# Reordering the steps of a graph-GRU kernel and the work ahead of its first step

### What is the reference?

```python
A = adj * alpha[0] + eye
d = A.sum(axis=2) ** -0.5
x = layernorm(x + relu((d[:, :, None] * A * d[:, None, :]) @ x @ W.T + b))

A = (adj != 0)
h = x
for l in range(5):
    m = h @ weight[l]
    agg = einsum('bij,bid->bjd', A, m)
    gi, gh = agg @ w_ih.T + b_ih, h @ w_hh.T + b_hh
    r = sigmoid(i_r + h_r); z = sigmoid(i_z + h_z)
    n = tanh(i_n + r * h_n)
    h = (1 - z) * n + z * h
x = layernorm(x + h * nodemask[..., None])
```

### What does the change do?

In the loop, VectorE makes the candidate's sum of step n ahead of the state sum of step n-1; statistics go to other places, and the low half of the state (`half[..., 1, :]`) is made behind the reset product instead of at the start of the slot. ScalarE makes the high half of step n+2 behind the reset gate, where it made that of n+3 at the slot's end, and scales the first layer's state one slot later. GpSimd forms the first layer's state behind the differences of step n-1 instead of ahead of them. Ahead of the loop, ScalarE makes the second half of `xd` for octet 0, linear and convolution alternate by halves, and the aggregation and message weights of step 0 come ahead of the second half of octet 1's convolution and of its residual.

```diff
--- before.py
+++ after.py
@@ -222,6 +222,7 @@
         deg_done = sem("deg_done")
         d_inv_done = sem("d_inv_done")
         adj01_done = sem("adj01_done")
+        xd_half_done = [sem(f"xd_half_done{i}") for i in range(2)]
         xd_done = sem("xd_done")
         adjT_mm = sem("adjT_mm")
         normT_done = sem("normT_done")
@@ -407,7 +408,10 @@
 
             def convolve(o, parts):
                 for b, e in parts:
-                    wait(pe, xd_done, quads(o, e))
+                    if o == 0:
+                        pe.wait_ge(xd_half_done[b // QUAD], 1)
+                    else:
+                        wait(pe, xd_done, quads(o - 1, e))
                     wait(pe, normT_done, quads(o, e))
                     wait_tile("conv", o, e)
                     for i in range(b, e):
@@ -448,17 +452,20 @@
             pe.wait_ge(ident_set, 2)
             turn_adj(0, HALVES)
             turn_misc()
-            convolve(0, HALVES)
+            convolve(0, HALVES[:1])
             pe.wait_ge(misc_set, 1)
-            linear(0, HALVES)
+            linear(0, HALVES[:1])
+            convolve(0, HALVES[1:])
             turn_top()
+            linear(0, HALVES[1:])
             turn_adj(1, HALVES)
             turn_weights()
-            convolve(1, HALVES)
-            linear(1, HALVES)
+            convolve(1, HALVES[:1])
             pe.wait_ge(turned_set, 3)
             aggregate(0)
             message_weights()
+            convolve(1, HALVES[1:])
+            linear(1, HALVES)
             turn_adj(2, HALVES)
 
             for n in range(LAST_SLOT + 1):
@@ -536,6 +543,14 @@
                     act.wait_ge(msg_mm, l + 1)
                     nc.scalar.activation(msg_hi[:, l, :], bank[:, cols(i, i + GATES)], ACT.Copy).then_inc(msg_hi_set, 1)
 
+            def spread_part(o, b, e):
+                wait(act, d_inv_done, quads(o, e))
+                wait_x(act, o, b, e)
+                for i in range(b, e):
+                    last = nc.scalar.activation(xd[:, cols(i)], x1_of(o)[:, cols(i)], ACT.Copy,
+                                                scale=d_inv[:, o % TINY, i:i + 1])
+                last.then_inc(xd_half_done[b // QUAD], 1)
+
             def take_conv(o, parts):
                 for b, e in parts:
                     wait(act, conv_mm, quads(o, e))
@@ -587,20 +602,26 @@
                     nc.scalar.activation(nat[:, s % 2, 0, cols(b, e)], x1_of(o)[:, cols(b, e)], ACT.Copy,
                                          scale=MESSAGE_SCALE).then_inc(nat0_hi_done, (e - b) // QUAD)
 
+            spread_part(0, *HALVES[1])
             take_conv(0, HALVES)
             for b, e in HALVES:
                 normed(norms[0], norm_sems[0], 0, b, e).then_inc(x1_done, 1)
                 first_hi(0, ((b, e),))
-            take_conv(1, HALVES)
             turn_weights()
+            take_conv(1, HALVES[:1])
             agg_hi_part(0)
             message_weights()
+            take_conv(1, HALVES[1:])
             first_norm(1)
             first_hi(1, HALVES)
             act.wait_ge(biases_set, 1)
             act.wait_ge(unscale_set, 1)
 
             for n in range(LAST_SLOT + 1):
+                s = n - 1
+                if is_first_layer(s):
+                    wait(act, h0_sum_done, octet_of(s) + 1)
+                    nc.scalar.activation(h_of(s), h_of(s), ACT.Copy, scale=1.0 / MESSAGE_SCALE).then_inc(h0_done, 1)
                 if is_step(n - 1):
                     wait(act, cand_done, n)
                     wait(act, h_done, n - 2)
@@ -618,6 +639,13 @@
                 if n < 2:
                     take_conv(n + 2, HALVES)
 
+                s = n + 2
+                if is_later_layer(s):
+                    wait(act, z_mm, s - OCTETS + 1)
+                    wait(act, h_done, s - OCTETS + 1)
+                    nc.scalar.activation(half[:, s % OCTETS, 0, :], h_of(s), ACT.Copy,
+                                         scale=MESSAGE_SCALE).then_inc(half_hi_done, 1)
+
                 layernorms(n, 0)
                 if is_step(n + 1):
                     agg_hi_part(n + 1)
@@ -629,21 +657,10 @@
                     nc.scalar.activation(z_gate[:, n % 2, :], ps_rz[:], ACT.Sigmoid, bias=bias_rz[:, 1:2],
                                          scale=unscale[:, 1:2]).then_inc(z_done, 1)
 
-                if is_first_layer(n):
-                    wait(act, h0_sum_done, octet_of(n) + 1)
-                    nc.scalar.activation(h_of(n), h_of(n), ACT.Copy, scale=1.0 / MESSAGE_SCALE).then_inc(h0_done, 1)
-
                 if n < 2:
                     first_norm(n + 2)
                 if is_first_layer(n + 2):
                     first_hi(n + 2, WHOLE)
-
-                s = n + 3
-                if is_later_layer(s):
-                    wait(act, z_mm, s - OCTETS + 1)
-                    wait(act, h_done, s - OCTETS + 1)
-                    nc.scalar.activation(half[:, s % OCTETS, 0, :], h_of(s), ACT.Copy,
-                                         scale=MESSAGE_SCALE).then_inc(half_hi_done, 1)
 
         @block.vector
         def _(dve):
@@ -788,17 +805,18 @@
                 first_sum(0, b, e)
                 first_statistics(0, b, e)
             scale_weights()
+            first_lo(0, HALVES[:1])
             degree(1, HALVES)
+            first_lo(0, HALVES[1:])
             add_loops(1, HALVES)
-            first_lo(0, HALVES)
             state_weights()
             pattern(1)
+            agg_lo_part(0)
+            message_weights()
             for b, e in HALVES:
                 residual(1, b, e)
                 first_sum(1, b, e)
                 first_statistics(1, b, e)
-            agg_lo_part(0)
-            message_weights()
             degree(2, HALVES)
             add_loops(2, HALVES)
             pattern(2)
@@ -808,13 +826,6 @@
                 s = n + 1
                 if is_first_layer(s):
                     first_lo(s, WHOLE)
-                s = n + 2
-                if is_later_layer(s):
-                    wait(dve, half_hi_done, pairs(s))
-                    nc.vector.scalar_tensor_tensor(half[:, s % OCTETS, 1, :], h_of(s), MESSAGE_SCALE,
-                                                   half[:, s % OCTETS, 0, :], ALU.mult, ALU.subtract)\
-                        .then_inc(half_lo_done, 1)
-
                 for o in hT_at(n - 1):
                     wait(dve, hT_mm, o + 1)
                     for b in range(BATCH):
@@ -826,6 +837,11 @@
                     residual(o, 0, BATCH)
                 for o in adjT_at(n - 1):
                     add_loops(o, WHOLE)
+                for o in adjT_at(n - 4):
+                    first_statistics(o, 0, BATCH)
+                for o in hT_at(n - 2):
+                    wait(dve, w_done, quads(o))
+                    statistics(norms[1], norm_sems[1], o, 0, BATCH)
                 for o in adjT_at(n + 2):
                     degree(o, WHOLE)
 
@@ -835,6 +851,13 @@
                     wait(dve, n_done, n)
                     nc.vector.scalar_tensor_tensor(cand[:], ps_n[:], bias_hn[:], r_gate[:], ALU.add, ALU.mult)\
                         .then_inc(rh_done, 1)
+
+                s = n + 2
+                if is_later_layer(s):
+                    wait(dve, half_hi_done, pairs(s))
+                    nc.vector.scalar_tensor_tensor(half[:, s % OCTETS, 1, :], h_of(s), MESSAGE_SCALE,
+                                                   half[:, s % OCTETS, 0, :], ALU.mult, ALU.subtract)\
+                        .then_inc(half_lo_done, 1)
 
                 if n < 2:
                     for b, e in HALVES:
@@ -848,24 +871,18 @@
                 if is_step(n + 1):
                     agg_lo_part(n + 1)
 
+                if n < 2:
+                    for b, e in HALVES:
+                        first_statistics(n + 2, b, e)
+                if is_step(n):
+                    wait(dve, rh_done, n + 1)
+                    wait(dve, in_mm, n + 1)
+                    nc.vector.tensor_tensor(cand[:], ps_n[:], cand[:], ALU.add).then_inc(cand_done, 1)
+
                 s = n - 1
                 if is_step(s):
                     wait(dve, zdiff_done, s + 1)
                     nc.vector.tensor_tensor(h_of(s), n_gate[:, s % 2, :], diff[:], ALU.add).then_inc(h_done, 1)
-
-                if n < 2:
-                    for b, e in HALVES:
-                        first_statistics(n + 2, b, e)
-                for o in adjT_at(n - 4):
-                    first_statistics(o, 0, BATCH)
-                for o in hT_at(n - 2):
-                    wait(dve, w_done, quads(o))
-                    statistics(norms[1], norm_sems[1], o, 0, BATCH)
-
-                if is_step(n):
-                    wait(dve, rh_done, n + 1)
-                    wait(dve, in_mm, n + 1)
-                    nc.vector.tensor_tensor(cand[:], ps_n[:], cand[:], ALU.add).then_inc(cand_done, 1)
 
                 if n == 0:
                     degree(3, HALVES)
@@ -904,7 +921,8 @@
```

(19 more changed lines are left out.)

### Where does the old version spend its time?

The page is one execution under the profiler, slowest core; times in us unless marked ns, Lnnn a source line. Parts: engine busy times, 40 slices in busy tenths (PEclk is TensorE's granted clock), DMA queues, the critical chain, the costliest instruction groups (busy, mean ns, idle before and its releaser), DMA issues. The chain is left out here.

```text
span 933.1 us, 13585 instructions
## 1 busy us (share of the span) xinstructions
PE 826.1 (89%) x4953; PEld 456.2 (49%) x4953; DVE 688.5 (74%) x888; ACT 584.8 (63%) x705; POOL 578.6 (62%) x448
## 2 busy tenths in 40 slices
PE   4877999989998789999998789999999789999960
PEld 3644555545554355555554345555555344445430
DVE  5765877878787678778788768787778766676663
ACT  2464655756657775657657776756666786666635
POOL 4466755666558775755657875757547766555454
PEclk9697999999999999999999999999999999999995
DMA  8210634433232645342233355243212335333203
GB/s 219 69 30 16 130 53 91 65 89 52 46 74 41 135 91 124 59 91 46 52 67 64 65 133 140 47 91 68 46 24 46 67 91 114 58 56 68 46 0 90
DMA packets 218461, 68.90 MB, mean 74 GB/s; under 512 B 167446, under 2 KB 218396, under 8 KB 218396
## 3 DMA queue, kind: packets, MB, share of 16 engines
q1 hardware_dynamic: 216352, 67.12, 35.2%
q10 hardware_dynamic: 2044, 0.92, 0.4%
HBM read 17.70 MB, written 8.39 MB: 28 GB/s over the span
## 5 line engine op out<-in xcount | busy, mean ns | idle before, releaser
L954 POOL TENSOR_TENSOR diff<-h,n_gate 128x1024 f32<-128x1024 f32 x80 | 190.3, 2378 | 204.2 <-ACT n_gate L607 204.2
L957 POOL TENSOR_TENSOR diff<-diff,z_gate 128x1024 f32<-128x1024 f32 x80 | 189.7, 2372 | 6.3
L836 DVE SCALAR_TENSOR_TENSOR cand<-ps_n,bias_hn,r_gate 128x1024 f32<-128x1024 f32 x80 | 102.6, 1282 | 92.7 <-PE ps_n L390 69.5
L854 DVE TENSOR_TENSOR h<-n_gate,diff 128x1024 f32<-128x1024 f32 x80 | 99.6, 1245 | 77.2 <-POOL diff L957 77.2
L629 ACT ACTIVATE z_gate<-ps_rz,bias_rz,unscale 128x1024 f32<-128x1024 f32 x80 | 96.3, 1204 | 83.3 <-PE ps_rz L390 81.5
L607 ACT ACTIVATE n_gate<-cand,miscT,unscale 128x1024 f32<-128x1024 f32 x80 | 99.2, 1240 | 56.7 <-DVE cand L868 56.4
L549 ACT ACTIVATE x<-x,shift,rstd 128x128 f32<-128x128 f32 x256 | 106.9, 484 | 26.1 <-POOL shift L924 26.1
L777 DVE SCALAR_TENSOR_TENSOR agg_lo<-ps_agg,agg_hi 128x1024 f16<-128x1024 f32 x80 | 97.6, 1220 | 27.2 <-ACT agg_hi L576 27.1
L616 ACT ACTIVATE r_gate<-ps_rz,bias_rz,unscale 128x1024 f32<-128x1024 f32 x80 | 95.8, 1198 | 31.8 <-PE ps_rz L390 31.7
L576 ACT ACTIVATE agg_hi<-ps_agg 128x1024 f16<-128x1024 f32 x80 | 81.4, 1017 | 51.3 <-PE ps_agg L444 51.1
L386 PE MATMUL ps_rz<-half,w_hh_lo 128*128 128x512 f16 x320 | 97.4, 386 | 16.9 <-ACT r_gate L616 9.3
(11 more groups left out here) (108 smaller groups left out, 1406.6 us busy)
## 6 DMA issues: line engine op xcount, KB each, us to landing
out_dram<-x SPq DMA_DIRECT2D x16, 512.0 KB, 4.1
adj_raw<-in_adj_dram SPq DMA_DIRECT2D x15, 512.0 KB, 4.9
x<-in_x_dram SPq DMA_DIRECT2D x15, 512.0 KB, 5.5
nat<-half SPq DMA_TRANSPOSE x64, 4.3
adj_raw<-in_adj_dram SPq DMA_DIRECT2D x2, 256.0 KB, 4.8
x<-in_x_dram SPq DMA_DIRECT2D x2, 256.0 KB, 5.9
weight_in<-in_L_gnn_weight_dram ACTq DMA_DIRECT2D x1, 320.0 KB, 6.4
half<-nat SPq DMA_TRANSPOSE x16, 4.3
```

Of the source, the lines that this page charges most:

```text
L836: nc.vector.scalar_tensor_tensor(cand[:], ps_n[:], bias_hn[:], r_gate[:], ALU.add, ALU.mult)\
L854: nc.vector.tensor_tensor(h_of(s), n_gate[:, s % 2, :], diff[:], ALU.add).then_inc(h_done, 1)
L954: nc.gpsimd.tensor_tensor(diff[:], h_of(s), n_gate[:, s % 2, :], ALU.subtract).then_inc(diff_done, 1)
L957: nc.gpsimd.tensor_tensor(diff[:], diff[:], z_gate[:, s % 2, :], ALU.mult).then_inc(zdiff_done, 1)
```

### What were the times without the change?

| | before |
|---|---|
| timed, median of 3 runs | 937.63 us (937.01 to 938.04) |
| profiled execution | 935.47 us, span 933.1 us |
| TensorE busy | 826.1 us (89%) |
| VectorE busy | 688.5 us (74%) |
| ScalarE busy | 584.8 us (63%) |
| GpSimd busy | 578.6 us (62%) |
| transpose `nat<-half`, issue to landing | median 4.3 us |
| `n_gate` to `diff` (L954): GpSimd idle | 204.2 us |
| `n_gate` (L607): ScalarE idle | 56.7 us |

### What was predicted before the run?

The prediction took TensorE to bound most of the loop, with VectorE, ScalarE and GpSimd holding steps at changes of round above its time. It summed 937.6 - 20 - 4 - 3 = about 911 us, 8 times in 10 between 893 and 931.

### Faster or slower?

Faster: a run takes 3.9% less time than it did.

The changed kernel takes 901.92 us (median of 4 runs, 899.34 to 902.57) beside 937.84 us (937.01 to 938.10) for the kernel before on the same chip: ratio 0.9613, 95% interval 0.9593 to 0.9634, or 35.9 us less. The profiled execution has a span of 897.6 us, 35.5 us less than before.

The account below looks back on a forecast made before the run.

Parts of the forecast that it names:

- a ring of waits: Steps at changes of round: candidate's sum stands behind the state sum, which waits for GpSimd, and 1.41 us statistics; TensorE idle 2.48 us.
- The changes of round: Four or five steps at each of three changes, partly at start and end: 13.5 to about 12 us, about 20 us.
- GpSimd's sum of halves ahead of its difference: In steps where new first layer meets old output: this 2.13 us sum precedes the difference; moving it behind helps.
- The ordinary steps: Light stretches of the loop: at most half of 4 us idle per 100 us gained, nothing to 8 us, entered as 4.
- The start: Ahead of the loop: ScalarE's copies of turned weights some 6 us earlier, half given back by next octet's norm: 3 us.
- The way to slower: Low half about 4 us later in a step; if landings stretch, TensorE waits 0.3 us in 64 steps: 950 us; slower 0.10.

### Why the prediction came out as it did

**The main cause.** The gain lies in the loop: the new loop behind the old start took 896.1 us, the old loop behind the new start 936.7. It comes of opening a ring of waits without closing another. Before, VectorE's state sum of the step before, with its wait for GpSimd, stood ahead of the candidate, and the tanh, the reset gate and TensorE's next products wait for the candidate. Putting the state sum back there alone brought the changed kernel from 901.9 to 923.7 us, so 22 of the 36 us hang on it. But the exchange only pays because ScalarE's high half of the state, which waits for the state sum, was also taken from in front of the tanh. With the exchange kept and the high half back in its old place the kernel took 976.0 us, 38 us more than before, and with the low half back in its old place as well 939.2 us, no gain either. In both, the steps of the last round took 9.95 us, a ring from candidate over state sum, high half, tanh, reset gate and two products to the next candidate. With the whole change, TensorE is busy 99.81 of 100 us in an ordinary stretch where it was 95.92. The 13 us that remained with the state sum put back were not taken apart; the statistics of the norms, which the change moves from in front of the candidate too, were not put back by themselves.

**The changes of round, expected to give about 20 us: right in size, partly wrong in the reason.** These are the steps in which a new group's first layer meets the old group's output. The prediction took four or five of them at each of three changes to fall from 13.5 to about 12 us. Six steps at each change gave 8.31, 8.26 and 4.38 us, 20.95 together; the step of 13.51 us that it had read fell to 12.44, five at the first change by 0.96 to 2.78 us. The reason given was the candidate behind the state sum and the statistics, and GpSimd's sum of halves ahead of its difference. The first holds, though the statistics' share was not tried: of TensorE's 29.3 us of waits for the candidate's sum in the trace of before, 24.1 us lay at these changes, and all are gone. Its waits for the update gate (`z_gate`) came up in their place, 12.1 us there where they were 5.2. The second does not: with the sum of halves back ahead of the difference the kernel took 902.9 us, no measurable loss. Its 2.13 us stand in the trace of before ahead of the difference; why they cost nothing was not tried further, but with the state sum no longer ahead of the candidate, the candidate does not wait for the differences behind them.

**The ordinary steps, expected to give 4 us: the term that was mis-sized.** They gave 14.6 us. The prediction took at most half of the 4 us idle per 100 us, called it nothing to 8 us, and entered 4; over the 451 us of the three ordinary stretches between start and changes of round the half alone is 9 us. Busy time between 105 and 264 us (us; PE, PEld, DVE, ACT, POOL; granted clock, DMA share, GB/s), first of the kernel before:

```profile
105.00:264.00 159.00, 153.46 (x957) 85.61 (x957) 125.25 (x136) 98.69 (x105) 98.50 (x60) 1.00 0.37 70
```

and of the changed kernel:

```profile
105.00:264.00 159.00, 158.03 (x1001) 89.80 (x1000) 141.50 (x142) 102.68 (x111) 112.26 (x62) 1.00 0.34 70
```

The idle time went from 5.54 to 0.97 us, nearly all of it, not half. The ring delayed these steps too when a next octet's work was in them (at 160.63 us the state sum had waited 3.06 us for GpSimd, and the candidate followed only at 161.78): a cycle of four steps took 11.04 + 11.63 + 9.72 + 8.92 = 41.3 us before and takes 9.93 + 10.05 + 10.45 + 8.92 = 39.35 us. TensorE's waits in that window were 2.5 us for the candidate and 2.8 us for the reset gate (1.21 us at 205.65 and 0.92 us at 208.92 in one such step). On ScalarE the reset gate stands behind the tanh, which waits for the candidate, so both hang on the candidate's place, and there was no ground for halving them.

**The start, expected to give 3 us: wrong.** The step that failed is that earlier copies of the turned weights shorten the way into the loop, with half given back by the next octet's norm. The copies did start 5.9 us earlier, and nearly all of it was given back: the first step's reset product started at 43.57 us instead of 43.76, since TensorE's list has another wait ahead of it, for the residual sum of the next octet, which the message weights now delay. Further on it costs: the second step's reset gate is 4.7 us late. Beside their own measurements of the kernel before, the old start under the changed loop is about 4.4 us faster than the new one (ratios 0.9566 and 0.9613); the new start under the old loop made no difference (936.7 beside 936.8 us), although its second gate was 5.5 us late. In the traces the old loop is 4.75 us late at the fourth gate and 2.2 us at the last; why it takes up the delay was not settled.

**The way to slower: half seen.** The prediction feared that the low half, made later in the slot, would reach the aggregation late through its transpose. The transposes landed in 4.3 us (median) as before, and TensorE's waits for them come to 1.0 us in 3 places. What the move of the halves was worth was missed altogether: it was priced as a risk and was a condition of the gain. The low half's longer time, below, was not foreseen either.

**The sum.** Expected 20 + 4 + 3 = 27 us; measured 35.9, in the spans 20.95 + 14.57 - 1.33 + 1.31 (behind the last gate) = 35.5 us. The total lay 9 us above the measured time because the ordinary steps gave 10.6 us more than expected and the start 4.3 us less; that two misses went against each other is luck.

### What carries over to other kernels?

When one instruction is moved off a ring, look on every other engine at what waits for that instruction and stands in front of something urgent. Here the state sum could leave the candidate's way only because the copy that waits for it left the tanh's way too. With that second move left out the kernel was 38 us slower than before, and with the low half put back as well it was no faster than before; with the first move left out some 13 of the 36 us remained. Idle time of the bounding engine that hangs on one releaser, also as small pieces in ordinary steps, is worth counting whole when that releaser is removed, less what the next wait in line takes back: here 24.1 us of waits for the candidate went at the changes of round and 6.9 us of waits for the update gate came. Bringing a piece of the start forward gains nothing until every wait ahead of the first instruction of the loop in each list has moved with it.

### What did the runs show of the hardware?

VectorE and GpSimd were each 49 us busier for the same work. The low half (128x1024, both inputs in SBUF) took a median of 1.215 us before and 2.33 us in the changed kernel, where it runs beside GpSimd's difference. In the last round of the changed kernel (timeline):

```profile
799.18 2.35 POOL L968 TENSOR_TENSOR diff<-diff,z_gate 128x1024 f32<-128x1024 f32 x1
...
799.45 3.17 DVE L858 SCALAR_TENSOR_TENSOR half<-h,half 128x1024 f16<-128x1024 f32 x1
...
802.53 1.21 DVE L794 SCALAR_TENSOR_TENSOR agg_lo<-ps_agg,agg_hi 128x1024 f16<-128x1024 f32 x1
```

The low half began 0.27 us behind GpSimd's instruction, which ended at 801.53, and itself ended at 802.62, 1.09 us later, about as if it had begun its 1.2 us when GpSimd was through. In the kernel with only ScalarE's high half back in its old place the low half started first:

```profile
868.47 1.21 DVE L858 SCALAR_TENSOR_TENSOR half<-h,half 128x1024 f16<-128x1024 f32 x1
868.59 3.33 POOL L968 TENSOR_TENSOR diff<-diff,z_gate 128x1024 f32<-128x1024 f32 x1
...
869.61 1.22 DVE L794 SCALAR_TENSOR_TENSOR agg_lo<-ps_agg,agg_hi 128x1024 f16<-128x1024 f32 x1
```

Here it kept 1.21 us, and GpSimd's took 3.33 instead of 2.35. The next VectorE instruction, with one input in PSUM, ran beside the same GpSimd instruction in 1.22 us and was not slowed. The Trainium skill, page "SBUF — State Buffer", section "Who interferes with whom", has this rule: a VectorE instruction with two SBUF inputs contends with a GpSimd instruction that reads SBUF, the shared ports are an exclusive lock and the order of issue decides which of the two waits, while a VectorE instruction with at most one SBUF input, outside the modes that use both port pairs, does not contend. This case's traces agree in all three points: 3.17 us when the low half came second, 3.33 us for GpSimd's when that came second, and 1.22 us with one input in PSUM. The state sum at a change of round shows the same: at 301.96 us, 0.07 us behind GpSimd's sum of halves of 2.12 us, it took 3.13 us where it took 1.22 in an ordinary case (291.45 us). What the collision costs the kernel was not isolated. TensorE stood idle only 0.97 us between 105 and 264 us, so it cost little there; in the last round the steps went from 8.95 to 9.07 us on average (1.7 us in all).

TensorE's rate also fell after waits in the first steps: after a wait of 2.46 us a pair of products took 1.06 instead of 0.59 us (granted clock 0.50, before 1.00), so that 1.51 us of delay in one tile became 4.04 us at the gate product. A wait alone did not decide it: before, it had waited 2.44 us at the same place and went on at 1.00, and late in the loop a wait of 2.06 us was followed by a granted clock of 0.62 in the changed kernel and of 1.00 in the same step of the same loop behind the old start.
